# Row gathers dealt out between weight pieces, and the first slot's TensorE work placed around the turn of the second slot's rows

## The diff under test

FETCHED now lists, for each expert 2 to 7, the slots whose gathers are issued among that expert's pieces, at most one at a place; slots 12 to 22 move from behind expert 3 into experts 4 to 7. No scatter is issued between pieces any more: all 21 come behind the last expert, and slot s waits for s + 44 items of hid where it was s + 42. In the first slot, TensorE does the turn of item 2's hidden values and the down products of item 1 in the third item instead of the fourth, with the turn of slot 1's rows between them; ScalarE and VectorE follow that order.

```diff
--- before.py
+++ after.py
@@ -70,12 +70,11 @@
 
 
 CLEAR = SLOTS - HI_COLS // DIM
-FETCHED = {2: (CLEAR, 9), 3: (9, SLOTS)}
-
-
-
-SCATTERED = {4: (0, 2), 5: (2, 4), 6: (4, 5), 7: (5, 7)}
-PACE = 42
+FETCHED = {2: (CLEAR, 9), 3: (9, 12), 4: (12, 18), 5: (18, 20), 6: (20, 21), 7: (21, SLOTS)}
+
+
+
+PACE = 44
 
 SHARES_AT = ITEMS - 22
 SHARE_PARTS = 6
@@ -474,10 +473,9 @@
                     out=y_dram[:, :], out_offset=bass.IndirectOffsetOnAxis(ap=dst_i[:, s:s + 1], axis=0),
                     in_=rows[:, s, :], in_offset=None).then_inc(scattered, 16)
 
-            def beside_piece(e, k):
-                if e in SCATTERED and SCATTERED[e][0] + k < SCATTERED[e][1]:
-                    scatter(SCATTERED[e][0] + k)
-
+            def fetch(e, n):
+                if FETCHED[e][0] + n < FETCHED[e][1]:
+                    gather(FETCHED[e][0] + n)
 
             pool.wait_ge(w_ready, 2)
             for e in (2, 3):
@@ -486,9 +484,10 @@
                     ins = low(e, k)
                     if k < 2 and from_raw(e) is raw:
                         ins.then_inc(raw_free[k], 1)
+                    if k < 2:
+                        fetch(e, k)
                 tail_low(e).then_inc(w_ready, 1)
-                for s in range(*FETCHED[e]):
-                    gather(s)
+                fetch(e, 2)
 
             steps = 0
             for e in range(RING, EXPERTS):
@@ -505,23 +504,25 @@
 
 
                 high(0)
+                fetch(e, 0)
                 for k in range(len(PIECES)):
                     if k < 2:
                         high(k + 1)
+                        fetch(e, 1 + 2 * k)
                     steps += 1
                     pool.wait_ge(whi_step, steps)
                     ins = low(e, k)
                     if k < 2:
                         ins.then_inc(raw_free[k], 1)
-                        beside_piece(e, k)
+                        fetch(e, 2 + 2 * k)
                 tail_low(e).then_inc(w_ready, 1)
-                beside_piece(e, 2)
+                fetch(e, 5)
 
 
             nc.gpsimd.iota(tokens, [[HALF, HALVES], [1, IN_HALF], [IN_HALF, P]], base=0, channel_multiplier=0,
                            allow_small_or_imprecise_dtypes=True).then_inc(pool_step, 1)
 
-            for s in range(SCATTERED[EXPERTS - 1][1], SENT):
+            for s in range(SENT):
                 pool.wait_ge(hid_done, s + PACE)
                 scatter(s)
                 if s == SHARES_BEHIND:
@@ -637,14 +638,17 @@
                 s, j = step_of(i)
                 if i < ITEMS:
                     silu(i)
-                if j == turned_at(s) and s + 1 < SLOTS:
+                if j == turned_at(s) and s + 1 < SLOTS and s > 0:
                     slot_hi(s + 1)
                 if i == ITEMS:
 
                     scale_first(0)
                     scale_first(1)
-                if i >= 1:
+                if i >= 1 and i != STEPS:
                     hidden_hi(i - 1)
+                if i == STEPS - 1:
+                    hidden_hi(i)
+                    slot_hi(1)
 
                 if 3 <= i < 6:
                     expert_hi(2, i - 3)
@@ -950,15 +954,18 @@
 
                 if i == 0:
                     second_lo(1).then_inc(second_ready, 1)
-                if j == turned_at(s) and s + 1 < SLOTS:
+                if j == turned_at(s) and s + 1 < SLOTS and s > 0:
                     slot_lo(s + 1)
                 if i == ITEMS:
 
                     dve.wait_ge(weight_ready, 1)
                     mix(0)
                     mix(1)
-                if 1 <= i <= ITEMS:
+                if 1 <= i <= ITEMS and i != STEPS:
                     hidden_lo(i - 1)
+                if i == STEPS - 1:
+                    hidden_lo(i)
+                    slot_lo(1)
                 if i == 1:
                     second_lo(2)
                 if i == 2:
@@ -1251,19 +1258,23 @@
                     pe.wait_ge(y_out, SENT + 1)
                     for b in range(1, KC * HALVES):
                         join(b, 0, first=True)
-                if 1 <= i <= ITEMS:
+                if 1 <= i <= ITEMS and i != STEPS:
                     turn_hidden(i - 1)
                 if j == 2 and 0 < s < SLOTS - 1:
 
                     pe.wait_ge(w_ready, at_of[s + 1][0])
                 if i == ITEMS + 1:
                     join(0, 0, first=True)
-                if i >= 2:
+                if i >= 2 and i != STEPS:
                     if i == 2:
                         pe.wait_ge(w_ready, 1)
                     if i == 2 + STEPS:
                         pe.wait_ge(w_ready, STAGED + 1)
                     down(i - 2, at_of[(i - 2) // STEPS][1])
+                if i == STEPS - 1:
+                    turn_hidden(i)
+                    turn_slot(1)
+                    down(i - 1, at_of[0][1])
 
 
             for t in range(TILES // HALVES):
```

## The computation

```python
c = x @ W.T + ((x @ A[idx].T) @ B[idx].T) * s[idx]            # conditioned rows, 1024 x 256
logits = c @ w_gate.T                                          # 8 experts
weights = softmax_integer(logits); top_w, top_i = top_k(weights, 2)
top_w = top_w / top_w.sum(-1)
for e in range(8):
    h = silu(c @ w1[e].T) * (c @ w3[e].T)                      # 704 hidden
    out += combine[:, e:e+1] * (h @ w2[e].T)
return x + out
```

## Where the time went without the edit

| | |
|---|---|
| median of three runs | 217.43 us |
| profiled execution | 215.68 us, its span 213.2 us |
| TensorE (PE) busy | 196.2 us, 92% |
| VectorE (DVE) busy | 106.0 us, 50% |
| ScalarE (ACT) busy | 82.7 us, 39% |
| GpSimd (POOL) busy | 134.6 us, 63% |
| mean granted TensorE clock | 0.968 |

### Its profile

The page is one execution under the profiler, slowest core; times in us unless marked ns, Lnnn a source line. Parts: engine busy times, 40 slices in busy tenths (PEclk is TensorE's granted clock), DMA queues, the critical chain, the costliest instruction groups (busy, mean ns, idle before and its releaser), DMA issues.

```text
span 213.2 us, 3870 instructions
## 1 busy us (share of the span) xinstructions
PE 196.2 (92%) x1209; PEld 172.1 (81%) x1209; DVE 106.0 (50%) x306; ACT 82.7 (39%) x224; POOL 134.6 (63%) x118
## 2 busy tenths in 40 slices
PE   8699998999999944599999999999999999999992
PEld 6378996888988742589898899889888898889872
DVE  0677997954444210425443445435566544444484
ACT  2565673489432110223333233223333234324470
POOL 8200006499898778999999999999233474114700
PEclk9999999999999975599999999999999999999999
DMA  6998221999980336326436445400502211100725
GB/s 145 410 375 311 97 98 52 341 308 362 346 344 28 101 104 93 50 98 200 149 121 196 153 126 171 149 28 25 197 27 75 52 48 54 49 28 25 279 118 198
DMA packets 14402, 32.66 MB, mean 153 GB/s; under 512 B 2384, under 2 KB 7632, under 8 KB 14256
## 3 DMA queue, kind: packets, MB, share of 16 engines
q1 hardware_dynamic: 10704, 25.17, 34.8%
q0 software_dynamic: 2128, 5.64, 9.5%
q10 hardware_dynamic: 1552, 1.61, 2.3%
HBM read 25.45 MB, written 6.96 MB: 152 GB/s over the span
## 4 chain that ended last, share of the span: by engine, by line
PE 67%; DVE 10%; DMA 8%; another core or an unknown queue 6%; issue 3%; ACT 3%; SPq 1%; DVEq 0%; POOLq 0%
PE gu L1162 23%; PE gu L1171 11%; PE ya L1199 6%; PE ht L1178 6%; PE ya L1200 5%; PE ya L1201 5%; DMA x<-x_t 3%; DVE w_all L842 2%; DMA rows<-expert_rows 2%; PE xt L1142 2%; DMA rows<-cond_rows,src_i 2%; DVE hid L867 1%; DMA expert_rows<-rows,dst_i 1%; PE ya L1194 1%
## 5 line engine op out<-in xcount | busy, mean ns | idle before, releaser
L1162 PE MATMUL gu<-w_all,xs_hi 128*128 (+2 forms) x276 | 72.1, 384 | 0.1
L867 DVE TENSOR_TENSOR hid<-gu,sg 128x256 f32<-128x256 f32 x46 | 19.5, 424 | 70.9 <-ACT sg L606 69.3
L1162 PEld LDWEIGHTS gu<-w_all,xs_hi 128*128 128x128 f32 x276 | 47.7, 192 | 4.6 <-issue 0.3
L457 POOL TENSOR_TENSOR w_all<-raw,w_all 128x1024 fp32r<-128x1024 f32 (+2 forms) x15 | 46.9, 3139 | 2.8 <-DVE w_all L855 2.7
L606 ACT ACTIVATE sg<-gu 128x256 f32<-128x256 f32 x46 | 17.7, 385 | 78.6 <-PE gu L1171 65.6
L451 POOL DMA_INDIRECT rows<-cond_rows,src_i x22 | 22.4, 1020 | 32.1 <-DVE src_i L823 26.0
L1171 PE MATMUL gu<-w_all,xs_lo 128*128 (+1 forms) x138 | 41.1, 379 | 0.0
L1199 PE MATMUL ya<-w_all,h_hi 128*128 (+1 forms) x115 | 39.0, 339 | 1.6 <-DVE h_lo L882 1.2
L473 POOL DMA_INDIRECT expert_rows<-rows,dst_i x21 | 20.8, 991 | 28.5 <-DVE hid L867 11.8
L1178 PE MATMUL ht<-ident,hid 128*128 128x128 f32 x138 | 26.7, 275 | 7.4 <-DVE hid L867 5.2
L1200 PE MATMUL ya<-w_all,h_hi 128*128 (+1 forms) x115 | 33.0, 287 | 0.0
(11 more groups left out here) (189 smaller groups left out, 262.2 us busy)
## 6 DMA issues: line engine op xcount, KB each, us to landing
raw<-expert_weights SPq DMA_DIRECT2D x6, 896.0 KB, 5.5
raw<-expert_weights SPq DMA_DIRECT2D x6, 640.0 KB, 5.3
raw<-expert_weights SPq DMA_DIRECT2D x6, 512.0 KB, 4.5
expert_rows<-zeros SPq DMA_DIRECT2D x1, 2048.0 KB
rows<-expert_rows SPq DMA_DIRECT2D x4, 512.0 KB, 5.2
cond_rows<-c_rows ACTq DMA_DIRECT2D x4, 256.0 KB, 2.1
raw<-x_t SPq DMA_DIRECT2D x1, 1024.0 KB, 4.8
out_t<-raw SPq DMA_DIRECT2D x4, 256.0 KB, 2.3
```

What stands on the lines that cost most here:

```text
L457: return nc.gpsimd.tensor_tensor(lo_part(e, cols), from_raw(e)[:, cols], as_f32(hi_part(e, cols)), ALU.subtract)
L867: nc.vector.tensor_tensor(hid[i % HBUFS][:, :].rearrange("p (a b) -> p a b", b=P), bank[:, :].rearrange("p (a k b) -> p a k b", k=2, b=P)[ ...
L1162: nc.tensor.matmul(out, stay_hi[:, kc * P:(kc + 1) * P], moving(at, part + first + kc * P, n), start=kc == 0 and part == HI_COLS, stop=False)
```

## Expected

The prediction took TensorE to bound the kernel where the change acts. It summed 217.4 - 11.9 (gaps) - 0.4 (clock) - 0.5 (first slot) + 0.5 (late experts) = 205.1 us, with a range of 202.3 to 210.5.

## Measured

Run time went down by 3.9%.

The changed kernel takes 209.18 us (median of four runs, 207.38 to 211.44) against 216.8 us for the kernel before on the same chip: a ratio of 0.961, with a 95% interval of 0.9501 to 0.9718. (The ratio is that of the means and leaves out the changed kernel's longest run, which is 2.0% above its fastest and counts as slow.) Of its runs the longer ones have the lower mean TensorE clock, from 0.997 at 207.38 us to 0.975 at 211.44 us.

What follows compares the result with a forecast made beforehand.

Steps and rivals of the forecast that it cites:

- The main cause: Between 66.78 and 84.06 us, fourteen back-to-back gathers on GpSimd were taken to cause two ScalarE gaps and 11.9 us lost.
- The size of the gain there: At the fourteen gathers: nearly all of 11.9 us won back, and some 0.4 us of matmuls at the lower clock.
- What holds ScalarE up: In ScalarE's 4.76 and 9.51 us gaps: gathers occupy the DMA queues, so what it awaits, probably its own instructions, comes late.
- The first slot's new order: In the first slot, turns and a down product fill TensorE's 1.00 us wait for slot 1's rows: 0.5 us gained.
- Late experts: Experts 2 to 7 get gathers before their last piece; one TensorE wait up to 2.5 us possible, counted as 0.5 lost.
- The scatters now all run at the end ... so nothing is added there.: At the kernel's end: the last two scatters still hang on their results, so moving all scatters there adds no time.
- in no other stretch does ScalarE stand still like this: Claimed that ScalarE's 4.76 and 9.51 us gaps occur only inside the fourteen gathers, 66.78 to 84.06 us.
- The forecast's slower case: Any gather delays ScalarE, dealing out only spreads the gaps, late experts add 2 us: 219.5 us; slower by over 1%: 0.03.

Runs made afterwards that it cites:

- the scatters last: The kernel before with the change's scatters alone, all 21 behind the last expert, and its own run of fourteen gathers: 217.08 us, ratio 1.0018.

## Looking back

### Why the prediction was right, and which of its steps missed

**The main cause.** GpSimd issued fourteen gathers back to back, one each 1.25 us from 66.78 to 84.06 us. During them TensorE's signals that a product is finished reached ScalarE up to 12.48 us behind the end that the profile gives, and the pipeline of product, silu, turn and down product stood still. With the same gathers dealt out between pieces of weight conversion, twelve items (four slots) take 27.43 us in place of 39.83: 12.40 us, more than the whole gain. With the gathers alone dealt out, and scatters and first slot as before, they take 27.36. With the fourteen in their run but a quarter of the bytes the kernel takes 217.07 us, no less than before, so it is not the bytes. Cut into two runs of seven, the same gathers cost 5.7 us in place of 12.4, so it is that they stand in one run, and not their number. What in the chip lets a run of these DMAs hold up TensorE's signals was not shown.

**The size of the gain there.** The forecast took all of the 11.9 us by which a product of the kernel before came behind TensorE's beat (at 89.22 us, due at 77.28), plus 0.4 for the lower clock behind it: 12.3. Measured 12.40. Right.

**What holds ScalarE up.** The forecast took it that the run keeps the DMA queues occupied, so that what ScalarE waits for, probably its own instructions, comes late. The second half named the wrong thing: ScalarE started 0.02 and 0.03 us behind the raise of the semaphore, and it was TensorE's signal that was late. The first half is neither shown nor refuted: with a quarter of the bytes the queue's packets still took 30.6% of the DMA engines' time, against 40.5%. The 12.3 us didn't depend on either, since all that they needed was that the loss goes with the run.

**The first slot's new order, 0.5 us gained.** Not shown. In the order of before, TensorE waits 1.00 us for slot 1's rows; the new order fills this with turns and down products. It brings TensorE's second product of slot 1 from 40.22 to 39.48 us, but at 44.23 TensorE waits for VectorE again and 0.18 us are left, 0.16 of which this execution was ahead already at its first item. In the eight profiled executions items 0 to 12 take 28.2 to 28.9 us with the new order and 27.7 to 28.7 with the old: no gain that shows. In the changed kernel 1.28 us were lost instead; there ScalarE stood 3.02 us for the last piece of expert 2's weights, against 0.54 before, and the other kernels vary between. With only this order undone in the changed kernel the median was 210.75 us against 209.18, but the profiled execution places none of that in the first slot.

**Late experts, 0.5 us lost.** It was forecast that expert 4 would be complete at about 91 us and that one wait might follow. It was complete at 89.9, and TensorE waits for no weights of GpSimd. That hangs on the scatters having left the pieces: with them still there, experts 6 and 7 came late, TensorE waited 2.56 and 3.79 us, and the kernel took 213.86 us.

**"The scatters now all run at the end ... so nothing is added there."** This is the step that failed. The forecast looked only at the last two scatters, which indeed hang on their results as before. But GpSimd is free at 140 us, when several scatters are already due, and sends six back to back: a run of the very kind that the change removes. ScalarE gets its next signal 2.9 us late, and the last stretch (18 items) takes 45.22 us against 41.52. With the same scatters in the kernel before, where they come one per item, it takes 42.74: by that comparison, of one execution each, 2.5 us are the run of six and 1.2 the rest of the new placement. In the changed kernel with only the first slot's order undone, TensorE's clock fell to 1.2 GHz behind this pause (2.50 us there), from 152 to 158 us, and the stretch took 48.83 us. The changed kernel's own longer runs have a lower mean clock too, 0.975 at 211.44 us against 0.997 at 207.38.

The sign was there in the trace of the kernel before. The forecast says that in no other stretch does ScalarE stand still like this. But behind five indirect DMAs back to back, three of them scatters, from 170.18 to 176.31 us, there is one more silu whose wait ends at no releaser:

```profile
177.38 0.39 ACT L606 ACTIVATE sg<-gu 128x256 f32<-128x256 f32 x1 [3.52 <-remote]
```

Its product had ended at 175.67 by the profile, 1.7 us ahead of it.

The forecast's gains and losses come to 12.3 us won in all, and thus 205.1 us. The profiled spans give 12.4 won, 1.3 lost in the first slots and 3.7 in the last, 7.6 in all. The measured 209.18 us lies in the range of 202.3 to 210.5, on its upper side, because of the end and the first slots. (The forecast's slower case, 217.4 and 2 us more, comes to 219.4 us and not 219.5.)

### What to carry to other kernels

Look in GpSimd's timeline for indirect DMAs that follow each other without a pause, and in ScalarE's for waits that end long after the product they wait for, or at no releaser: here the two belonged together, and dealing the DMAs out between other work gave back 12.4 us in that stretch at no cost in work. When such work is moved, look where GpSimd will be free with several DMAs due at once: a queue of waits that are all fulfilled is the next run. And what leaves GpSimd's busy stretch counts as well as what is dealt into it, since the weights of later experts hang on the same engine: with the scatters left among the pieces, only 2.6 of the 216.5 us were gained.

### What the runs showed of the hardware that was not expected

- The signal of a finished matmul can come long behind the end that the profile gives: 3.6, 12.48 and 4.9 us for three items in a row in the run of fourteen gathers, 2.9 us in the run of six scatters. In the run of fourteen, TensorE's held-up signals came in their program order.
- What a run costs is not in proportion to its length, and not fixed by it. Between items 12 and 24 the fourteen cost 12.4 us, 12.7 with a quarter of the bytes and 10.8 with the scatters last, each against 27.4 us without a run; the two of seven cost 4.1 and 1.6 us, the six 2.5. The first of the two sevens and the fourteen have a stretch at half the clock in their cost. In the kernel before, the run of five gathers at 32.75 to 40.23 us and that of three at 53.11 to 56.59 delayed the signal of no gate and up product by more than 0.02 us; a later run of five (scatters and the two share gathers, 170.18 to 176.31 us) delayed one by 1.7 us.
- Each gather or scatter of 128 rows keeps GpSimd 0.94 to 1.05 us, but for one or two early gathers of each kernel with 1.67 to 1.74, and in a run the next follows 0.30 us later, whether a row has 256 bytes or 1,024.
